# Adjacency product as 64-row tiles with one PSUM bank per graph, and attention-times-values with the two graphs alternating

## The chip, the cores and the metric

The kernel runs on one core of one Trainium2 chip. The metric is the device time of one execution in microseconds (us). The core has five engines that run their own instruction streams and meet at semaphores: TensorE (PE, matrix products into PSUM; its weight loads are listed apart, as PEld), VectorE (DVE), ScalarE (ACT), GpSimd (POOL) and SyncE (SP, which issues the transfers).

## What is computed

128 graphs of 64 nodes with 256 features pass through four layers; each layer's output is added to its input and normalised. The first layer is the one that the change touches most:

```python
for _ in range(3):                                   # STEPS
    a_in = jnp.einsum('nm,bmd->bnd', in_mat, h)      # in_mat and out_mat are both adj,
    a_out = jnp.einsum('nm,bmd->bnd', out_mat, h)    # so one product serves
    z = sigmoid(_lin(av, w3_w, w3_b) + _lin(h, u3_w, u3_b))
    r = sigmoid(_lin(av, w4_w, w4_b) + _lin(h, u3_w, u3_b))
    hv = tanh(_lin(av, w5_w, w5_b) + _lin(r * h, u5_w, u5_b))
    h = (1.0 - z) * h + z * hv
```

The second layer is an attention without softmax, weighted by the adjacency; the third is attention with 8 heads, masked by the adjacency, where `o = einsum('bhnm,bhmd->bhnd', attn, v)` is the product that the change also touches; the fourth is a graph attention with leaky ReLU.

## The kernel before

Sixteen groups of eight graphs go through one after the other. In a group, graphs lie in pairs: the 128 partitions hold two graphs of 64 nodes (b = 0, 1), and four such pairs (t = 0 to 3) lie side by side. Feature-major tiles such as `h`, `ah`, `al` are [128 features, 2 feature halves f, 512 tokens], and the 512 tokens run over t, then b, then node.

The work is cut into three streams. A is the first layer (psA, two PSUM banks), B the second and the attention of the third (psB, four banks), C the rest (psC, two banks). Every engine walks the same hand-written list `ORDER` (lines 36 to 54), in which the streams are interleaved and work on different groups at once: one pass of the list is one iteration, in which each stream does one group's worth of work. `whole_program` (line 256) runs iterations -3 to 0 unrolled, 1 to 12 as a loop and 13 to 15 unrolled, so the first and last ones have only some of the streams.

Stream A does three steps per group. One step is, in order: `neighbours` (the adjacency product), `gate_u`, `gate_r`, `gate_z`, `gate_w`, `gate_v` (weights times features), `update` on DVE, and `turn_h` (h back to token-major `h_tok`). Step 0 starts from `x_in` after `turn_x`. The three adjacency products of one group lie in three different surroundings of `ORDER`: step 0 behind `turn_x` and ahead of `turn_c`; step 1 between `relate` and `mix1`; step 2 between two of the `scores` chunks.

`neighbours` on PE (line 480) multiplies, for each feature half f and each pair t, `src[:, t, f half]` (the stationary operand, 128 tokens by 128 features) with the block-diagonal matrix `adjT_bd` (128 by 128, the two graphs' 64 by 64 blocks on the diagonal and zeros beside them). Bank f of psA takes the four results of half f. Behind bank f, ACT rounds it into `ah` (line 761) and DVE puts the remainder into `al` (line 957); `ah` plus `al` is the fp32 value as two fp32r numbers. `gate_u` (line 493) writes bank f again, so for each f it waits on `al_ready` f + 1 (line 497). Step 0 waits for h0_ready f + 1, the copy of bank f of the transposed x, since it writes into the same bank.

Every fp32 matmul stands in the trace as two records, each with its weight load; an fp32r matmul stands as one.

`attend` (line 654) multiplies transposed probabilities (128 by 64 stationary) with `vbd` (128 by 66 moving). The results of graph b land on partitions 64b to 64b + 63, that is in one half of PE's columns; the loops run t, then b, then the four r. `divide` on DVE waits for its end.

Of the kernel before, what the change touches and what calls it, by code (L numbers as in the profile page):

```python
# [22 lines left out]
ALU = mybir.AluOpType  # L23
# [3 lines left out]
P = 128  # L27
# [39 lines left out]
def gnn_kernel(nc, x, adj, w3, w3_b, u3, u3_b, w4, w4_b, w5, w5_b, u5, u5_b, Wq, Wk, Wv,  # L67
               w_qkv, w_proj, b_proj, ln_gamma, ln_beta, W, a, beta, out):
    BATCH, N, D = x.shape
    T = 4  # L70
    GT = T * P
    GROUPS = BATCH * N // GT
    H = D // P
    HD = D // HEADS
    R = P // HD
# [6 lines left out]
    with ExitStack() as ctx:  # L82
        def sb(name, shape, dt=F32):
            return ctx.enter_context(nc.sbuf_tensor(name, shape, dt))

        def sig(name, per=0):
            return Signal(ctx.enter_context(nc.semaphore(name)), per)


        psA = ctx.enter_context(nc.psum_tensor("psA", [P, 2, GT], F32))  # L90
# [20 lines left out]
        adjT_bd = sb("adjT_bd", [P, P])  # L111
# [10 lines left out]
        h = sb("h", [P, H, GT])  # L122
        hh, hl = sb("hh", [P, H, GT], F32R), sb("hl", [P, H, GT], F32R)
        ah, al = sb("ah", [P, H, GT], F32R), sb("al", [P, H, GT], F32R)
# [71 lines left out]
        h0_ready = sig("h0_ready", H)  # L196
        u_ready, u_copied, zsum_ready = (sig(n, STEPS * H) for n in ("u_ready", "u_copied", "zsum_ready"))
        hh_ready, hl_ready = sig("hh_ready", STEPS * H), sig("hl_ready", STEPS * H)
        aT_ready = sig("aT_ready", STEPS * H)
        ah_ready, al_ready = sig("ah_ready", STEPS * H), sig("al_ready", STEPS * H)  # L200
# [45 lines left out]

        pair0, pair1 = psB[:, 0:2, :], psB[:, 2:4, :]

        def run(chunks, i):

            for stream, name, n, late in ORDER:
                g = i + {"A": 3, "B": 2, "C": 1}[stream] - late
                if name in chunks and not (isinstance(g, int) and not 0 <= g < GROUPS):
                    chunks[name](g, n)

        def whole_program(eng, chunks):
            for i in range(-3, 1):
                run(chunks, i)
            with eng.Fori(1, GROUPS - 3) as g:
                run(chunks, g)  # L260
            for i in range(GROUPS - 3, GROUPS):
                run(chunks, i)
# [134 lines left out]
        def _(pe):  # L397
# [21 lines left out]
            for i in range(H):  # L419
                for c in range(H):  # L420
                    last = nc.tensor.matmul(psB[:, 3, i * D:(i + 1) * D], Wq_in[:, c, i * P:(i + 1) * P],
                                            Wk_in[:, c, :], start=(c == 0), stop=(c == H - 1))
# [7 lines left out]
            for i in range(H):  # L430
                for c in range(H):
                    last = nc.tensor.matmul(psA[:, 1, 2 * i:2 * i + 2], WT[:, c, i * P:(i + 1) * P],
                                            a_sb[:, :, c], start=(c == 0), stop=(c == H - 1))
# [44 lines left out]
                    last.then_inc(xT_ready.s, 1)  # L478

            def neighbours(g, step):  # L480
                src = x_in if step == 0 else h_tok
                if step > 0:
                    pe.wait_ge(htok_ready.s, htok_ready.at(g, 2 * step))
                for f in range(H):
                    if step == 0:
                        pe.wait_ge(h0_ready.s, h0_ready.at(g, f + 1))
                    for t in range(T):
                        last = nc.tensor.matmul(psA[:, f, t * P:(t + 1) * P],  # L488
                                                src[:, t, f * P:(f + 1) * P], adjT_bd[:, :],
                                                start=True, stop=True)  # L490
                    last.then_inc(aT_ready.s, 1)

            def gate_u(g, step):

# [159 lines left out]
            def attend(g, n):  # L654
                pe.wait_ge(probT_copied.s, probT_copied.at(g, R))
                for t in range(T):
                    for b in range(2):
                        for r in range(R):
                            last = nc.tensor.matmul(
                                psB[b * N:(b + 1) * N, t, r * H * (HD + 1):(r + 1) * H * (HD + 1)],  # L660
                                probsT[:, r, t * P + b * N:t * P + (b + 1) * N],
                                vbd[:, t, b, r, :, :].rearrange("p f d -> p (f d)"), start=True, stop=True)
                last.then_inc(heads_ready.s, 1)
# [29 lines left out]
            def mix3(g, n):  # L693
# [6 lines left out]

            whole_program(pe, dict(
                turn_x=turn_x, neighbours=neighbours, gate_u=gate_u, gate_r=gate_r, gate_z=gate_z, gate_w=gate_w, gate_v=gate_v, turn_h=turn_h,
                turn_y=turn_y, turn_c=turn_c, products_t=products_t, products_v=products_v, relate=relate,
                mix1=mix1, product_q=product_q, product_k=product_k, product_v=product_v, scores=scores,
                turn_probs=turn_probs, attend=attend, project=project, products_s=products_s, products_s2=products_s2,
                products_h=products_h, turn_att=turn_att, mix3=mix3))

        @block.scalar
        def _(act):
# [27 lines left out]
            for c in range(H):  # L737
                last = nc.scalar.copy(wa2h[:, c, :], wa32[:, c, 1:2].to_broadcast([P, P]))
# [17 lines left out]
                    nc.scalar.copy(hh[:, f, :], h[:, f, :]).then_inc(hh_ready.s, 1)  # L756

            def neighbours(g, step):
                for f in range(H):
                    act.wait_ge(aT_ready.s, aT_ready.at(g, step * H + f + 1))  # L760
                    nc.scalar.copy(ah[:, f, :], psA[:, f, :]).then_inc(ah_ready.s, 1)  # L761

            def gate_u(g, step):
                for f in range(H):
# [119 lines left out]
            def elu(g, n):  # L884
# [4 lines left out]

            whole_program(act, dict(  # L890
                turn_x=turn_x, neighbours=neighbours, gate_u=gate_u, gate_r=gate_r, gate_z=gate_z, gate_v=gate_v, update=update,
                turn_h=turn_h, normalise_x=normalise_x, normalise_y=normalise_y, normalise=normalise,
                turn_y=turn_y, turn_c=turn_c, products_t=products_t, products_v=products_v,
# [4 lines left out]
        def _(dve):  # L898
            f32 = lambda ap: ap.bitcast(F32)
            TT = nc.vector.tensor_tensor  # L900
# [23 lines left out]
            for b in range(2):  # L924
                rows = slice(b * N, (b + 1) * N)
# [26 lines left out]
                split_h(g, 0)  # L952

            def neighbours(g, step):
                for f in range(H):
                    dve.wait_ge(ah_ready.s, ah_ready.at(g, step * H + f + 1))
                    TT(al[:, f, :], psA[:, f, :], f32(ah[:, f, :]), ALU.subtract).then_inc(al_ready.s, 1)  # L957

            def gate_r(g, step):
                for f in range(H):  # L960
# [175 lines left out]
            def elu(g, n):  # L1136
# [6 lines left out]

            whole_program(dve, dict(
                turn_x=turn_x, neighbours=neighbours, gate_r=gate_r, gate_z=gate_z, update=update, turn_h=turn_h,
                stats_x=stats_x, stats_y=stats_y, stats=stats, turn_y=turn_y, turn_c=turn_c, products_t=products_t, relate=relate, mix1=mix1, residual1=residual1,
                softmax=softmax, divide=divide, project=project, residual2=residual2, logits3=logits3,
# [30 lines left out]
```

## Time and profile before

| | |
|---|---|
| three runs | 1733.64, 1725.94 and 1732.25 us, median 1732.25 |
| span of the profiled execution, first to last instruction | 1723.3 us |
| what a run has beyond the span | 2.6 to 10.3 us if the runs are set against this span; median 8.95 |
| PE busy | 1586.0 us (92%) |
| DVE, ACT, POOL busy | 1099.2 (64%), 848.9 (49%), 275.8 us (16%) |
| mean granted TensorE clock | 0.963 of full |

The profile prints the span only; no time of its own for the profiled execution stands beside it. PE's busy time says that records of PE cover the span, not that the array works at its peak: a record's end is modelled and records overlap. What a record costs is therefore read from the distance between two starts, or from a run of records as (length of the run less one record) over their number less one.

### The profile page before, as it was taken

The page shows a single profiled execution, that of the slowest core. Times are in us where ns is not written, and L with a number is a line of the kernel's source. Part 1 is how long each engine was busy: PE and PEld are TensorE (multiplying, and loading weights), DVE is VectorE, ACT ScalarE, POOL GpSimd, SP SyncE. Part 2 cuts the span into 40 slices and gives each one's busy share as a digit, 9 for nine tenths or more (in the row PEclk, how much of TensorE's full clock was granted, in tenths as well). Part 3 has the DMA queues.
Part 4 walks back from the last instruction along what each step waited for, and adds up shares of the span by engine and source line. Part 5 has one row for each costly group of instructions (what it writes and reads, how often), then busy time and mean ns, then how long its engine had stood idle before and what let it go on. Part 6 is the DMA issues. An engine that isn't in the chain of part 4 may idle for free.

```text
span 1723.3 us, 28989 instructions
## 1 busy us (share of the span) xinstructions
PE 1586.0 (92%) x11277; PEld 1301.9 (76%) x11277; DVE 1099.2 (64%) x2488; ACT 848.9 (49%) x1522; POOL 275.8 (16%) x287
## 2 busy tenths in 40 slices
PE   3889999999999999999999999999999999999754
PEld 3667787877888787877878787787878778787653
DVE  3444666748586675857577585757668575766553
ACT  3344545545454554545455455555555455544431
POOL 3001020202112020212112021211202121120211
PEclk9999999999999999999999999999999999999785
DMA  4000000000000000000000000000000000000000
GB/s 133 1 13 1 14 1 2 25 1 26 1 0 24 0 24 0 24 0 24 0 0 24 0 24 0 24 0 0 24 0 24 0 24 0 0 12 1 13 13 13
DMA packets 20888, 22.00 MB, mean 13 GB/s; under 512 B 1552, under 2 KB 19728, under 8 KB 20848
## 3 DMA queue, kind: packets, MB, share of 16 engines
q1 hardware_dynamic: 20224, 21.04, 3.8%
q0 software_dynamic: 624, 0.40, 0.1%
q8 instruction: 28, 0.46, 0.1%
q14 instruction: 12, 0.10, 0.0%
HBM read 13.05 MB, written 8.39 MB: 12 GB/s over the span
## 4 chain that ended last, share of the span: by engine, by line
PE 72%; DVE 16%; ACT 7%; issue 3%; POOL 1%; SPq 1%; DMA 1%; DVEq 0%; ACTq 0%; POOLq 0%
PE psA L450 32%; PE psC L465 6%; PE psB L450 5%; PE psB L465 5%; PE psA L530 5%; PE psA L488 4%; DVE th L977 3%; DVE h L980 3%; DVE th L974 3%; PE psB L591 2%; ACT vbd L858 2%; PE psB L549 2%; PE psC L697 2%; PE psB L602 2%; PE psB L649 1%
## 5 line engine op out<-in xcount | busy, mean ns | idle before, releaser
L974 DVE TENSOR_TENSOR th<-th,h 128x512 f32<-128x512 f32 x96 | 66.1, 688 | 202.8 <-ACT th L784 202.8
L530 PE MATMUL psA<-tr,u5t 128*128 128x512 f32 x384 | 172.6, 592 | 0.0
L390 POOL TENSOR_TENSOR pre<-pre,y 128x512 f32<-128x512 f32 x32 | 41.8, 1323 | 704.2 <-DVE pre L1142 704.2
L784 ACT ACTIVATE th<-psA,bias_h 128x512 f32<-128x512 f32 x96 | 66.0, 687 | 150.9 <-PE psA L530 150.5
L530 PEld LDWEIGHTS psA<-tr,u5t 128*128 128x128 f32 x384 | 71.7, 190 | 71.9 <-issue 69.0
L766 ACT COPY tz<-psA 128x512 f32<-128x512 f32 x96 | 56.1, 584 | 95.8 <-PE psA L450 95.8
L962 DVE SCALAR_TENSOR_TENSOR tr<-tr,h 128x512 f32<-128x512 f32 x96 | 65.2, 690 | 52.6 <-ACT tr L772 52.5
L756 ACT CAST hh<-h 128x512 fp32r<-128x512 f32 x96 | 58.1, 623 | 77.3 <-DVE h L980 77.3
L488 PE MATMUL psA<-adjT_bd,h_tok 128*128 128x128 f32 x512 | 70.9, 296 | 27.4 <-ACT h_tok L797 27.4
L450 PE MATMUL psA<-hh,u3h 128*128 128x512 f32 x192 | 81.4, 424 | 12.7 <-DVE al L957 11.6
L772 ACT ACTIVATE tr<-psA,bias_r 128x512 f32<-128x512 f32 x96 | 65.8, 686 | 54.0 <-PE psA L450 53.9
L778 ACT ACTIVATE tz<-tz,bias_z 128x512 f32<-128x512 f32 x96 | 69.0, 720 | 45.3 <-DVE tz L968 43.5
L1025 DVE TENSOR_TENSOR yTl<-psB,yTh 128x512 fp32r<-128x512 f32 x64 | 41.9, 688 | 75.5 <-ACT yTh L821 75.5
L802 ACT ACTIVATE y<-pre,ln_nbC,ln_rsC 128x256 f32<-128x256 f32 x128 | 66.6, 594 | 44.2 <-POOL ln_nbC L357 44.2
L488 PEld LDWEIGHTS psA<-adjT_bd,h_tok 128*128 128x128 f32 x512 | 65.4, 207 | 29.9 <-ACT h_tok L797 29.9
L968 DVE TENSOR_TENSOR tz<-psA,tz 128x512 f32<-128x512 f32 x96 | 66.3, 690 | 31.9 <-PE psA L450 30.6
L353 POOL TENSOR_TENSOR ln_rsC<-ln_veC,minus_half 128x4 f32<-128x4 f32 x48 | 48.7, 1014 | 234.6 <-DVE ln_nmC L1010 234.6
L957 DVE TENSOR_TENSOR al<-psA,ah 128x512 fp32r<-128x512 f32 x96 | 63.5, 685 | 29.5 <-ACT ah L761 29.3
L450 PE MATMUL psA<-ah,w5h 128*128 128x512 f32 x192 | 82.0, 427 | 0.0
L949 DVE TENSOR_TENSOR hl<-h,hh 128x512 fp32r<-128x512 f32 x96 | 74.6, 790 | 9.3 <-ACT hh L756 6.7
L450 PE MATMUL psA<-ah,w5l 128*128 128x512 f32 x192 | 78.5, 409 | 0.0
L450 PE MATMUL psA<-ah,w3h 128*128 128x512 f32 x192 | 78.3, 408 | 0.0
(240 smaller groups left out, 4736.2 us busy)
## 6 DMA issues: line engine op xcount, KB each, us to landing
x_in<-in_x_dram SPq DMA_DIRECT2D x16, 512.0 KB, 4.0
out_dram<-y SPq DMA_DIRECT2D x16, 512.0 KB, 3.2
probs<-in_L_gnn_w_w_dram SPq DMA_DIRECT2D x2, 512.0 KB, 5.8
y<-in_L_gnn_w_qkv_dram SPq DMA_DIRECT2D x2, 384.0 KB, 9.8
probsT<-in_L_gnn_u_w_dram SPq DMA_DIRECT2D x2, 256.0 KB, 5.8
probsT<-in_L_gnn_w_w_dram SPq DMA_DIRECT2D x1, 512.0 KB, 8.0
tz<-in_L_gnn_Wv_dram SPq DMA_DIRECT2D x1, 256.0 KB, 8.4
tr<-in_L_gnn_Wq_dram SPq DMA_DIRECT2D x1, 256.0 KB, 8.1
```

Source lines behind the costliest of these rows:

```text
L450: last = nc.tensor.matmul(out, w_[:, c, cols], x_[:, c, :], start=start and n == 0, stop=stop and n == 3 * H - 1, skip_group_check=reopened)
L465: last = nc.tensor.matmul(out, x_[:, c, rows], w_[:, c, cols], start=n == 0, stop=n == 3 * H - 1)
L488: last = nc.tensor.matmul(psA[:, f, t * P:(t + 1) * P], src[:, t, f * P:(f + 1) * P], adjT_bd[:, :], start=True, stop=True)
L530: last = nc.tensor.matmul(dst, u5t[:, c, cols], rh[:, c, :], start=False, stop=(c == H - 1))
L772: nc.scalar.activation(tr[:, f, :], psA[:, f, :], ACT.Tanh, bias=bias_r[:, f:f + 1], scale=0.5).then_inc(tr_ready.s, 1)
L778: nc.scalar.activation(tz[:, f, :], tz[:, f, :], ACT.Tanh, bias=bias_z[:, f:f + 1], scale=0.5).then_inc(tz_ready.s, 1)
L784: nc.scalar.activation(th[:, f, :], psA[:, f, :], ACT.Tanh, bias=bias_h[:, f:f + 1]).then_inc(th_ready.s, 1)
L802: nc.scalar.activation(dst[:, t, :], src[:, t, :], ACT.Identity, bias=ln_nb[s][:, t:t + 1], scale=ln_rs[s][:, t:t + 1]).then_inc(ln_out[s] ...
L949: TT(hl[:, f, :], h[:, f, :], f32(hh[:, f, :]), ALU.subtract).then_inc(hl_ready.s, 1)
L962: nc.vector.scalar_tensor_tensor(out=rh[:, f, :], in0=tr[:, f, :], scalar=1.0, in1=h[:, f, :], op0=ALU.add, op1=ALU.mult).then_inc(rh_read ...
L968: TT(tz[:, f, :], psA[:, f, :], tz[:, f, :], ALU.add).then_inc(zsum_ready.s, 1)
L974: TT(th[:, f, :], th[:, f, :], h[:, f, :], ALU.subtract).then_inc(d_ready.s, 1)
```

## The change

The adjacency product no longer uses the zeros of the block-diagonal matrix. For each f and t it is issued twice, once per graph: 64 rows of `src` (stationary 64 by 128) with that graph's 64 by 64 block (moving, 64 columns). So a step has 16 matmuls of 64 columns where it had 8 of 128. Bank b of psA now holds graph b, with eight pieces (f, t) of 64 columns; the semaphore `aT_ready` is raised by the last two matmuls of the step, one per bank. ACT and DVE still do two instructions each of 128 x 512, now one per graph; they read a bank straight and write `ah` and `al` in runs of 64 elements (helper functions `by_graph` and `of_graph`). Step 0 waits for both halves of h0_ready before its first matmul. In `attend`, the loops over b and r change places.

```diff
+        def by_graph(b):
+            return psA[:, b, :].rearrange("p (a n) -> p a n", n=N)
+
+        def of_graph(buf, b):
+            return buf[:, :, :].rearrange("p h (t b n) -> p (h t) b n", t=T, b=2)[:, :, b, :]
...
             def neighbours(g, step):
...
                 if step > 0:
                     pe.wait_ge(htok_ready.s, htok_ready.at(g, 2 * step))
-                for f in range(H):
-                    if step == 0:
-                        pe.wait_ge(h0_ready.s, h0_ready.at(g, f + 1))
+                else:
+                    pe.wait_ge(h0_ready.s, h0_ready.at(g, H))
+                for f in range(H):
                     for t in range(T):
-                        last = nc.tensor.matmul(psA[:, f, t * P:(t + 1) * P],
-                                                src[:, t, f * P:(f + 1) * P], adjT_bd[:, :],
-                                                start=True, stop=True)
-                    last.then_inc(aT_ready.s, 1)
+                        for b in range(2):
+                            rows = slice(b * N, (b + 1) * N)
+                            last = nc.tensor.matmul(psA[:, b, (f * T + t) * N:(f * T + t + 1) * N],
+                                                    src[rows, t, f * P:(f + 1) * P], adjT_bd[rows, rows],
+                                                    start=True, stop=True)
+                            if f == H - 1 and t == T - 1:
+                                last.then_inc(aT_ready.s, 1)
...
             def attend(g, n):
                 pe.wait_ge(probT_copied.s, probT_copied.at(g, R))
                 for t in range(T):
-                    for b in range(2):
-                        for r in range(R):
+                    for r in range(R):
+                        for b in range(2):
...
             def neighbours(g, step):
-                for f in range(H):
-                    act.wait_ge(aT_ready.s, aT_ready.at(g, step * H + f + 1))
-                    nc.scalar.copy(ah[:, f, :], psA[:, f, :]).then_inc(ah_ready.s, 1)
+                for b in range(2):
+                    act.wait_ge(aT_ready.s, aT_ready.at(g, step * H + b + 1))
+                    nc.scalar.copy(of_graph(ah, b), by_graph(b)).then_inc(ah_ready.s, 1)
...
             def neighbours(g, step):
-                for f in range(H):
-                    dve.wait_ge(ah_ready.s, ah_ready.at(g, step * H + f + 1))
-                    TT(al[:, f, :], psA[:, f, :], f32(ah[:, f, :]), ALU.subtract).then_inc(al_ready.s, 1)
+                for b in range(2):
+                    dve.wait_ge(ah_ready.s, ah_ready.at(g, step * H + b + 1))
+                    TT(of_graph(al, b), by_graph(b), f32(of_graph(ah, b)), ALU.subtract).then_inc(al_ready.s, 1)
```

PE's queue at the head of the loop, where step 2 lies between two chunks of scores, with the semaphores that a row waits for. Before:

```order
L638 MATMUL psB<-rel,v 64x64 x16
L483 ISA
L488 MATMUL psA<-adjT_bd,h_tok 128x128 [waits htok_ready]
L488 MATMUL psA<-adjT_bd,h_tok 128x128 x7
L638 MATMUL psB<-rel,v 64x64 x16
L497 ISA
L450 MATMUL psA<-hh,u3h 128x512 [waits hh_ready,al_ready]
```

The same place with the change:

```order
L648 MATMUL psB<-rel,v 64x64 x16
L490 ISA
L497 MATMUL psA<-adjT_bd,h_tok 128x64 [waits htok_ready]
L497 MATMUL psA<-adjT_bd,h_tok 128x64 x15
L648 MATMUL psB<-rel,v 64x64 x16
L507 ISA
L456 MATMUL psA<-hh,u3h 128x512 [waits hh_ready,al_ready]
```

Eight matmuls have become sixteen of half the columns; the neighbours in the queue and what they wait for are the same.

PE's queue from the transposes of x to those of the attention's output, where step 0 lies. Before:

```order
L476 MATMUL psA<-ident,x_in 128x128 [waits pre1_ready]
L476 MATMUL psA<-ident,x_in 128x128 x7
L486 ISA
L488 MATMUL psA<-adjT_bd,x_in 128x128 [waits h0_ready]
L488 MATMUL psA<-adjT_bd,x_in 128x128 x3
L486 REGISTER_ALU
L488 MATMUL psA<-adjT_bd,x_in 128x128 [waits h0_ready]
L488 MATMUL psA<-adjT_bd,x_in 128x128 x3
L549 MATMUL psC<-ident,o_tok 128x128 [waits o_ready,elu_ready]
```

The same place with the change:

```order
L482 MATMUL psA<-ident,x_in 128x128 [waits pre1_ready]
L482 MATMUL psA<-ident,x_in 128x128 x7
L492 ISA
L497 MATMUL psA<-adjT_bd,x_in 128x64 [waits h0_ready]
L497 MATMUL psA<-adjT_bd,x_in 128x64 x15
L559 MATMUL psC<-ident,o_tok 128x128 [waits o_ready,elu_ready]
```

The second wait on h0_ready is gone from the middle; the one at the head now waits for both copies.

## Rows read from the trace of the kernel before

**Rows 1.** The page: span and busy time.

```profile
span 1723.3 us, 28989 instructions
PE 1586.0 (92%) x11277; PEld 1301.9 (76%) x11277; DVE 1099.2 (64%) x2488; ACT 848.9 (49%) x1522; POOL 275.8 (16%) x287
```

**Rows 2.** The page: the chain of work that ended last, by line.

```profile
PE psA L450 32%; PE psC L465 6%; PE psB L450 5%; PE psB L465 5%; PE psA L530 5%; PE psA L488 4%; DVE th L977 3%; DVE h L980 3%; DVE th L974 3%; PE psB L591 2%; ACT vbd L858 2%; PE psB L549 2%; PE psC L697 2%; PE psB L602 2%; PE psB L649 1%
```

**Rows 3.** Groups by line and shape: busy us, mean ns, idle before.

```profile
L488 PE MATMUL psA<-adjT_bd,h_tok 128*128 128x128 f32 x512 | 70.9, 296 | 27.4 <-ACT h_tok L797 27.4
L659 PE MATMUL psB<-vbd,probsT 128*64 128x66 f32 x1024 | 43.5, 228 | 0.8 <-ACT probsT L869 0.8
L858 ACT COPY vbd<-psB 64x512 f32<-64x512 f32 x64 | 37.7, 590 | 37.3 <-PE psB L465 36.2
```

**Rows 4.** Timeline, step 2 (start us, us, engine, line): adjacency product to gate_u.

```profile
870.61 2.05 PE L488 MATMUL psA<-adjT_bd,h_tok 128*128 128x128 f32 x16 [1.78 <-ACT h_tok L797]
871.80 0.58 ACT L761 CAST ah<-psA 128x512 fp32r<-128x512 f32 x1 [1.25 <-PE psA L488]
872.42 0.69 DVE L957 TENSOR_TENSOR al<-psA,ah 128x512 fp32r<-128x512 f32 x1 [0.80 <-ACT ah L761]
872.59 0.49 PE L638 MATMUL psB<-rel,v 32*64 32x64 f32 x32
873.16 0.50 PE L450 MATMUL psA<-hh,u3h 128*128 128x512 f32 x1
```

**Rows 5.** Chain of waits in order of time, behind that place.

```profile
873.16 8.77 PE psA L450 x36
```

**Rows 6.** Timeline, eight records of 512 columns, and single records of two columns.

```profile
859.93 3.60 PE L530 MATMUL psA<-tr,u5t 128*128 128x512 f32 x8
842.32 0.25 PE L465 MATMUL psC<-wah,cTl 128*128 128x2 f32 x1
842.43 0.25 PE L465 MATMUL psC<-wah,cTh 128*128 128x2 f32 x1
```

**Rows 7.** Timeline, step 1: adjacency product to gate_u.

```profile
928.64 2.00 PE L488 MATMUL psA<-adjT_bd,h_tok 128*128 128x128 f32 x16
930.67 0.58 ACT L761 CAST ah<-psA 128x512 fp32r<-128x512 f32 x1 [0.31 <-PE psA L488]
931.29 1.28 DVE L957 TENSOR_TENSOR al<-psA,ah 128x512 fp32r<-128x512 f32 x2
933.01 0.48 PE L450 MATMUL psA<-hh,u3h 128*128 128x512 f32 x1
```

**Rows 8.** Timeline, step 0: attend to gate_u.

```profile
892.91 2.72 PE L659 MATMUL psB<-vbd,probsT 128*64 128x66 f32 x64
895.56 1.09 PE L476 MATMUL psA<-ident,x_in 128*128 128x128 f32 x8
896.25 1.07 ACT L747 COPY h<-psA 128x512 f32<-128x512 f32 x2 [2.40 <-PE psA L476]
897.97 2.04 DVE L949 TENSOR_TENSOR hl<-h,hh 128x512 fp32r<-128x512 f32 x2
899.94 1.27 DVE L957 TENSOR_TENSOR al<-psA,ah 128x512 fp32r<-128x512 f32 x2
900.67 0.50 PE L450 MATMUL psA<-hh,u3h 128*128 128x512 f32 x1 [0.86 <-DVE al L957]
```

**Rows 9.** Timeline, step 1 of the first group, at the lower clock.

```profile
59.51 3.65 PE L488 MATMUL psA<-adjT_bd,h_tok 128*128 128x128 f32 x16 [0.97 <-ACT h_tok L797]
61.62 0.58 ACT L761 CAST ah<-psA 128x512 fp32r<-128x512 f32 x1 [2.16 <-PE psA L488]
```

**Rows 10.** Timeline and stretches (with the granted clock), step 2 in two iterations.

```profile
1167.63 2.75 PE L488 MATMUL psA<-adjT_bd,h_tok 128*128 128x128 f32 x16 [1.78 <-ACT h_tok L797]
...
1167.00:1171.00 4.00, 3.37 (x49) 3.03 (x49) 2.20 (x6) 1.75 (x4) 0.00 (x0) 0.73 0.00 0
871.00:875.00 4.00, 3.91 (x55) 3.34 (x55) 2.97 (x6) 1.31 (x3) 0.00 (x0) 1.00 0.00 0
```

## Prediction

> **What bounds the kernel now.** The page first: PE is busy 92% of the 1723.3 us span, no other engine over 64% [rows 1], and in the chain of work that ended last the largest line is PE L450 with 32%; L488, the adjacency product, has 4%, and the three DVE lines of `update` 9% together [rows 2]. So PE bounds most stretches, but not all: before the adjacency product of h_tok PE stood idle for 27.4 us in all, until ACT had copied h_tok [rows 3]. A stage must therefore be read where it lies. The adjacency product lies in three surroundings, and I read the timeline at each: step 2 [rows 4], step 1 [rows 7], step 0 [rows 8].
>
> At step 2 the chain goes through everything that the change touches. PE starts L488 at 870.61 after an idle 1.78 us; ACT starts `ah` at 871.80, when bank 0 is full, though bank 1 is only half written; DVE starts `al` at 872.42; PE starts gate_u at 873.16 [rows 4]. In the chain in order of time the next 8.77 us are PE without a gap [rows 5], so what gate_u loses there moves the rest of the iteration. At step 1 PE is the bound: gate_u starts at 933.01, behind the mix1 matmuls, and `al`, begun at 931.29, has its first half by about 931.95 [rows 7]. At step 0 it is DVE: `hl` runs from 897.97 and `al` follows at 899.94 without a break, PE waits 0.86 us for it [rows 8].
>
> **How long sixteen half-size matmuls take.** This is the first question, and two rows answer it. A record of 512 fp32 columns follows its predecessor after (3.60 - 0.59)/7 = 0.43 us [rows 6], so 64 columns need about 0.054 us. But records that move only two columns still follow each other at 0.11 us (842.32, 842.43) [rows 6]: with 128 stationary columns the weight load sets the pace. Today's stage has that pace too, (2.00 - 0.27)/15 = 0.115 us [rows 7]. The change halves the moving columns, which were not the limit, and doubles the weight loads: 32 records, each again with 128 stationary columns, now of 64 rows. The nearest row on whether the two row halves work side by side is the scores chunk, 32 x 64 tiles: 32 records in 0.49 us, (0.49 - 0.22)/31 = 0.009 us each [rows 4], far below what one 64-column record needs alone. So loads in different rows do run side by side. Then each half has 16 records at 0.11 us, and the stage takes 1.8 us as before: a change that removes half the arithmetic removes no time. The bounds: 0.9 us if a load of 64 rows costs half (nothing in the rows excludes it, since no load here has 64 rows), and 3.6 us if loads of 128 columns cannot overlap. I take 1.8, by the two-column row.
>
> The Trainium skill (TensorE: Matmul & The Clock Gate, section LDWEIGHTS) says the same of a load, that its time goes with the columns and not with the rows. The Trainium skill (TensorEngine Tiling, section Theoretical Speedup) promises up to 2x where the contraction is 64 or less; by that rule the stage would take 0.9 us, and it is rival 1 below.
>
> **Step 2, the main term.** Bank 0 used to be full after half the stage; now both banks fill together and `aT_ready` rises at the end. The last record starts near 870.61 + 0.21 + 14 x 0.112 = 872.39 and ends some 0.22 us later, so `ah` starts at 872.63 instead of 871.80, 0.83 us later. Behind it hang ACT 0.58, DVE 0.69, and PE's gate_u, which waits for the first `al`: it starts at about 874.0. Nothing covers this: the scores chunk (0.49 us) already fitted into the gap. The second `al` comes 0.7 us after the first, while gate_u's first half takes 6 x 8.77/36 = 1.5 us [rows 5], so it does not bind. 16 groups x 0.83 = **+13.3 us**.
>
> **Step 1.** `ah` can start at 928.64 + 1.7 + 0.3 = 930.65 and `al` still at 931.29, since DVE is occupied until then; gate_u finds it ready, and the late bank costs nothing, with some 1 us to spare. What PE pays is the change of tile shape on both sides. The scores chunks show such an edge: L638 starts 0.2 us after the last L488 record, against 0.11 within the stage. Two edges at 0.09 us, x16 = **+3 us**; bounds 0 and 0.4 us each time (0 to 6 us). At steps 0 and 2 such an edge falls into idle time of PE.
>
> **Step 0 and attend.** Waiting for both copies of x delays the start by one copy, 0.5 us, and the late bank adds 0.5 us to `ah`. Against that, `attend` shrinks. It takes 2.72 us for 64 records [rows 8], 0.043 each; a lone 66-column record needs 0.055, so the column halves already overlap in part. Alternating graphs, two at a time, 32 x 0.057 + 0.2 = 2.0 us, 0.7 less. PE starts turn_x that much earlier, which pays for the copy: `ah` at about 898.75, its first half ready at 899.35, and `al` still at 899.94, because DVE is at `hl` until then. So in the loop both are worth **0**: attend's cover is DVE's own queue (`elu`, `divide`, `hl`). If that cover were gone, attend would be worth 11 us. In the last iteration, where it stands bare, it gives back 0.7 us: **-1 us** with the one before.
>
> **The first groups.** In the first iterations other streams are missing, and the clock is at 1.2 GHz in part: the stage takes 3.65 us, and `ah` starts 2.1 us after it [rows 9]; now it would start 3.7 us after. `al` then comes at 64.5 instead of 62.9, and gate_u, until now at 63.15, waits 1.35. The same half stage counts 0.7 more than in the loop at step 2 of the first two groups; step 0 of the first group loses a copy and half a stage, 2.1 us, that of the second about 1. Together **+5.5 us**, bounds 2 and 8.
>
> **Copies in runs of 64.** ACT's `vbd` copy, which writes runs of 32, takes 590 ns for 512 elements on 64 partitions [rows 3], the plain `ah` 0.58 us. So **0**; if 30 ns more each on the path of step 2, 1 us.
>
> Sum: 13.3 + 3 + 0 - 1 + 5.5 = +20.8 us. Against the span, 1723.3 becomes 1744; against the median of the runs shown, 1732.25, **1753 us**, 1.2% slower. The median lies 8.95 us above that span, and I keep the distance.
>
> **Rivals.** (1) *The tiles pay off*: a 64-row load takes half, the stage 0.9 us. Then step 2 gains nothing (`ah` at 870.61 + 0.21 + 14 x 0.056 + 0.22 = 871.8, as now), step 1 gains 0.85 - 0.15 us of PE time, 11 us in all, attend 1: **1720 us**. It decides from a stage below about 1.3 us. For it: no row has a 64-row load. Against it: the 32-row loads of the scores never show a pace per tile under 0.05 us for 64 columns, so rows do not seem to help. (2) *Loads in the two row halves take turns*: the stage 3.6 us; step 2 loses 0.83 + 1.8, step 1 1.8 + 0.2, step 0 about 1.1, 5.7 x 16 + 5: **1829 us**. Against it speaks the scores chunk, 0.009 us per record. (3) *The clock*: in two iterations the granted clock fell to 1.2 GHz just behind this idle place: 0.73 on average over 4 us against 1.00 elsewhere, and the stage took 2.75 us [rows 10]. Such a drop costs about 1.5 us. Now PE waits 0.8 us longer there. If most of the thirteen full iterations drop, 10 x 1.5 on top: **1768 us**. (4) *Nothing to see*: a load somewhat cheaper by fewer rows (0.08 us) gives +5 at step 2, -7 at step 1, and +3 at the start: 1733.
>
> **How the numbers follow.** My forecast 0.60, rival 1 0.13, rival 2 0.06, rival 3 0.13, rival 4 0.08. The range leaves out rivals 1 and 2 (0.19) and holds the rest with the bounds of the terms: 1733 to 1772. No change means within 0.5%, 8.7 us, about what a measurement of this kernel can tell. Faster is rival 1: 0.13. Same is rival 4 and the low edge of the forecast: 0.13. Slower: 0.74.
>
> **What would show it.** Right: the adjacency product has twice the records in the same 1.8 us; at step 2 `ah` starts 2.0 us after PE instead of 1.2, and PE's idle time before gate_u grows by 0.8 us; attend takes 2.0 us while DVE's `al` at step 0 does not move; the distance from one iteration's step 2 to the next grows by about 1 us. Wrong: a stage near 0.9 us (rival 1) or 3.6 us (rival 2), or a gate_u at step 2 that starts as early as before; more stretches at 1.2 GHz behind step 2 would be rival 3.

## The result, and the profile after

The change makes the kernel slower: a median of 1787.12 us (1785.51 to 1788.74, 4 runs) against 1729.89 us for the kernel before (now 4 runs, 1725.94 to 1733.64), a ratio of 1.0325 with a 95% interval of 1.0301 to 1.0350. The forecast was 1.012 and a range that ends at 1772 us: the direction was right, the size was not.

The page of the changed kernel, span, busy time and the granted clock in 40 slices:

```profile
span 1783.7 us, 30513 instructions
...
PE 1619.9 (91%) x12045; PEld 1325.7 (74%) x12045; DVE 1097.6 (62%) x2488; ACT 845.1 (47%) x1522; POOL 276.0 (15%) x287
...
PEclk8879898999999999999999999999999999999785
```

Against [rows 1], DVE, ACT and POOL do the same work in the same time; the span is 60.4 us longer and PE's busy time 34 us. The mean granted clock fell from 0.963 to 0.933. Since the clock has two levels, 2.4 and 1.2 GHz, that is (1 - 0.963) x 2 x 1723 = 128 us at the lower one before, and (1 - 0.933) x 2 x 1784 = 239 us now. The spans differ by 60.4 us and the medians by 57.2; everything that follows stretch by stretch compares one execution of each kernel.

The timeline at step 2 of one iteration (start us, us, engine, line), the answer to [rows 4]:

```profile
806.54 2.00 PE L497 MATMUL psA<-adjT_bd,h_tok 64*128 64x64 f32 x32 [1.79 <-ACT h_tok L807]
808.57 1.07 ACT L771 CAST ah<-psA 128x512 fp32r<-128x512 f32 x2 [2.08 <-PE psA L497]
809.19 1.29 DVE L967 TENSOR_TENSOR al<-psA,ah 128x512 fp32r<-128x512 f32 x2 [1.64 <-ACT ah L771]
809.93 0.79 PE L456 MATMUL psA<-hh,u3h 128*128 128x512 f32 x1 [0.98 <-DVE al L967]
810.53 0.63 PE L456 MATMUL psA<-hh,u3l 128*128 128x512 f32 x1
810.95 0.63 PE L456 MATMUL psA<-hl,u3h 128*128 128x512 f32 x1
...
812.96 0.39 PE L456 MATMUL psA<-hh,u3l 128*128 128x512 f32 x1
813.19 0.39 PE L456 MATMUL psA<-hl,u3h 128*128 128x512 f32 x1
```

32 records take 2.00 us where 16 took 2.05 us: half the columns, and next to no time gained. `ah` starts 2.03 us after the product instead of 1.19, gate_u 3.39 us after it instead of 2.55. Then comes what the forecast did not have: the records of gate_u follow each other at 0.42 us here, and at 0.23 us a few records later (8.77/36 = 0.24 in [rows 5]). The granted clock from 809.5 to 810.5 us is 0.50, its lower level.

Steps 1 and 0 of the changed kernel, timeline, the answers to [rows 7, 8]:

```profile
866.34 0.28 PE L601 MATMUL psB<-tTh,yTl 128*128 128x128 f32 x1
866.54 2.00 PE L497 MATMUL psA<-adjT_bd,h_tok 64*128 64x64 f32 x32
868.47 1.99 PE L612 MATMUL psB<-v,rel 128*128 128x256 f32 x8
871.12 0.48 PE L456 MATMUL psA<-hh,u3h 128*128 128x512 f32 x1
...
830.83 2.10 PE L669 MATMUL psB<-vbd,probsT 128*64 128x66 f32 x64
834.67 2.00 PE L497 MATMUL psA<-adjT_bd,x_in 64*128 64x64 f32 x32 [0.73 <-ACT h L757]
838.58 0.50 PE L456 MATMUL psA<-hh,u3h 128*128 128x512 f32 x1 [0.88 <-DVE al L967]
```

Before, the last record ahead of step 1's product and the first behind it:

```profile
928.53 0.27 PE L591 MATMUL psB<-tTh,yTl 128*128 128x128 f32 x1
930.48 1.89 PE L602 MATMUL psB<-v,rel 128*128 128x256 f32 x8
```

At step 1, gate_u comes 4.58 us after the product's start instead of 4.37. Of these 0.21 us, 0.09 lie at the edge behind the product (866.54 to 868.47 is 1.93 us, 928.64 to 930.48 was 1.84) and most of the rest in the mix1 matmuls right behind it. The edge ahead lies before the product's start and comes on top: 866.34 to 866.54 is 0.20 us, where 928.53 to 928.64 was 0.11. In all, step 1 costs 0.30 us. At step 0, from attend's start to gate_u's it is 7.75 us instead of 7.76, though attend itself takes 2.10 instead of 2.72.

Where the 60.4 us lie is shown by three stretches of each execution: from 30 us to step 2 of the third group, the thirteen iterations from there to step 2 of the last group, and the rest. The columns are the length, the busy us of PE, PEld, DVE, ACT and POOL, the granted clock, and the DMA's share and GB/s. Before:

```profile
30.00:272.15 242.15, 218.63 (x1342) 173.61 (x1342) 127.03 (x260) 109.98 (x194) 19.96 (x19) 0.95 0.02 7
272.15:1566.05 1293.90, 1252.66 (x9126) 1031.54 (x9126) 882.84 (x2003) 679.70 (x1222) 214.66 (x208) 0.99 0.03 10
1566.05:1723.30 157.25, 106.39 (x764) 88.99 (x764) 82.63 (x218) 52.00 (x95) 26.89 (x28) 0.77 0.03 11
```

The changed kernel:

```profile
30.00:291.73 261.73, 230.72 (x1471) 182.65 (x1471) 126.07 (x259) 108.78 (x193) 20.00 (x19) 0.88 0.02 7
291.73:1623.56 1331.83, 1273.82 (x9750) 1045.97 (x9751) 881.99 (x2003) 676.97 (x1222) 214.88 (x208) 0.96 0.03 10
1623.56:1783.70 160.14, 107.54 (x780) 89.79 (x780) 82.35 (x218) 51.73 (x95) 26.91 (x28) 0.75 0.03 11
```

The start takes 19.6 us more, with the clock at 0.88 instead of 0.95; the thirteen iterations 37.9 us more, with 0.96 instead of 0.99; the end 2.9 us. The delays read above, 0.84 us at step 2 and 0.30 at step 1, explain at most 13 x 1.14 = 14.8 us of the 37.9. Where the clock falls is told by the ten us that begin 2 us after each start of step 2's product. In the changed kernel the mean granted clock there is 0.66 to 0.83 in all thirteen iterations; before it is 0.87 in two and 1.00 in eleven. The question for the chip was how much of the rest this is, and what brings it about.

### The profile page after: what moved, and what is told of

Its sections match the earlier page's. It is cut to its first block, busy times and chain, and to the rows that moved or that the text cites. A ratio compares the mean times of both kernels' runs of the same rounds, so it can differ in the third digit from the quotient of the medians.

```text
span 1783.7 us, 30513 instructions
## 1 busy us (share of the span) xinstructions
PE 1619.9 (91%) x12045; PEld 1325.7 (74%) x12045; DVE 1097.6 (62%) x2488; ACT 845.1 (47%) x1522; POOL 276.0 (15%) x287
## 4 chain that ended last, share of the span: by engine, by line
PE 72%; DVE 16%; ACT 7%; issue 3%; POOL 1%; DMA 1%; SPq 1%; DVEq 0%; ACTq 0%; POOLq 0%
PE psA L456 33%; PE psC L471 6%; PE psB L456 5%; PE psB L471 5%; PE psA L540 5%; PE psA L497 5%; DVE th L987 3%; DVE h L990 3%; DVE th L984 3%; PE psB L601 2%; ACT vbd L868 2%; PE psB L559 2%; PE psC L707 2%; PE psB L612 2%; PE psB L659 1%
## 5 line engine op out<-in xcount | busy, mean ns | idle before, releaser
L456 PE MATMUL psA<-hh,u3h 128*128 128x512 f32 x192 | 96.8, 504 | 30.2 <-DVE al L967 30.2
L497 PE MATMUL psA<-adjT_bd,h_tok 64*128 64x64 f32 x1024 | 71.3, 294 | 27.2 <-ACT h_tok L807 27.2
L456 PE MATMUL psA<-hh,u3l 128*128 128x512 f32 x192 | 89.9, 468 | 0.0
L456 PE MATMUL psA<-hl,u3h 128*128 128x512 f32 x192 | 89.4, 466 | 0.0
L497 PEld LDWEIGHTS psA<-adjT_bd,h_tok 64*128 64x128 f32 x1024 | 66.4, 205 | 30.9 <-ACT h_tok L807 29.8
L771 ACT CAST ah<-psA 128x512 fp32r<-128x512 f32 x96 | 51.5, 589 | 78.4 <-PE psA L497 78.4
## 6 DMA issues: line engine op xcount, KB each, us to landing
y<-in_L_gnn_w_qkv_dram SPq DMA_DIRECT2D x2, 384.0 KB, 10.5
```

What stands on the lines that cost most here:

```text
L456: last = nc.tensor.matmul(out, w_[:, c, cols], x_[:, c, :], start=start and n == 0, stop=stop and n == 3 * H - 1, skip_group_check=reopened)
L497: last = nc.tensor.matmul(psA[:, b, (f * T + t) * N:(f * T + t + 1) * N], src[rows, t, f * P:(f + 1) * P], adjT_bd[rows, rows], start=True ...
```

## The experiments

Two theories stood against each other at first, and a third was formed on the first four runs. Theory 1: the clock falls because PE waits longer behind the product. Theory 2: it falls because the product itself keeps less of the array at work. Theory 3: it takes both together. All ratios are to the kernel before on the same chip, with 95% intervals.

**Late signal alone.** The old matmuls, with both signals at the end:

```diff
                     for t in range(T):
...
-                    last.then_inc(aT_ready.s, 1)
+                        if f == H - 1 and t >= T - 2:
+                            last.then_inc(aT_ready.s, 1)
```

> The old 128 x 128 matmuls in the old layout, but both signals to ACT rise with the last two matmuls, as in the change: only the later start of ah, no tiles. Theory 1 (the clock falls because PE waits 0.83 us longer behind the product at step 2): granted clock near 0.93 as in the change, some 45 us over the kernel before. Theory 2 (it falls because the product in half tiles keeps less of the array at work): clock near 0.96 as before, only the delay itself, 13 us in the loop and some 4 at the start, so +15 to +20 us.

Measured: 0.9991 (0.9971 to 1.0012), clock 0.967 (0.964 to 0.969 in its ten runs, 0.954 to 0.963 in the nineteen of the kernel before). The timeline at step 2 shows the delay, `ah` 1.87 us and gate_u 3.23 us after the product, 0.68 us later than before:

```profile
878.83 2.05 PE L488 MATMUL psA<-adjT_bd,h_tok 128*128 128x128 f32 x16 [1.79 <-ACT h_tok L798]
880.70 1.07 ACT L762 CAST ah<-psA 128x512 fp32r<-128x512 f32 x2 [1.92 <-PE psA L488]
882.06 0.50 PE L450 MATMUL psA<-hh,u3h 128*128 128x512 f32 x1 [0.76 <-DVE al L958]
```

and the stretch of the thirteen iterations shows why it is not seen in the time:

```profile
281.87:1571.92 1290.05, 1240.28 (x9126) 1022.67 (x9126) 880.96 (x2003) 676.18 (x1222) 215.04 (x208) 1.00 0.03 10
```

They take 1290.05 us, 3.9 less than before, at a clock that rounds to 1.00 instead of 0.99. 13 x 0.68 = 9 us of delay stand against low-clock time that this execution did not have. The start is another matter: it takes 251.87 us against 242.15, so that this execution as a whole is 5.6 us longer than that of the kernel before, and only the medians are level. Theory 1 falls: the wait alone does not take the clock. The bare price that theory 2 expected, +15 to +20 us, is missed as well; in the loop, a delay of under a microsecond per iteration was made up by the few stretches at 1.2 GHz that the kernel before has and this one mostly has not. Where these fall is a matter of how the iterations happen to line up; the runs of the kernel before spread over 1723.86 to 1738.26 us here; whether for the same reason was not tried.

**Half the columns alone.** Each matmul moves only the first graph's 64 columns; the results of the second graph of every pair are left out.

```diff
-                        last = nc.tensor.matmul(psA[:, f, t * P:(t + 1) * P],
-                                                src[:, t, f * P:(f + 1) * P], adjT_bd[:, :],
+                        last = nc.tensor.matmul(psA[:, f, t * P:t * P + N],
+                                                src[:, t, f * P:(f + 1) * P], adjT_bd[:, 0:N],
```

> The old layout, signals and 128-row loads, but each adjacency matmul moves 64 columns instead of 128; the results of the second graph of every pair are left out. If the weight load sets the pace, the stage keeps its 1.7 to 1.8 us from first to last record start. Theory 1: no delay, so clock near 0.96 and the time of before within 5 us. Theory 2: the array moves half the columns as in the change, clock near 0.93 and +25 to +40 us though nothing starts later.

Measured: 1.0096 (1.0065 to 1.0126), clock 0.946 (0.944 to 0.948 in its four runs). The timeline at step 2:

```profile
687.81 2.00 PE L488 MATMUL psA<-adjT_bd,h_tok 128*128 128x64 f32 x16 [1.79 <-ACT h_tok L797]
688.95 0.59 ACT L761 CAST ah<-psA 128x512 fp32r<-128x512 f32 x1 [1.19 <-PE psA L488]
```

Sixteen records that move 64 columns take 2.00 us, those that move 128 take 2.05: the weight load sets the pace. Nothing starts later (`ah` after 1.14 us), and yet the kernel is 1% slower, only by the clock. That is in the direction of theory 2, but a third of what it needs.

**Attend alone.**

```diff
                 for t in range(T):
-                    for b in range(2):
-                        for r in range(R):
+                    for r in range(R):
+                        for b in range(2):
```

> Only the loops of attend change places. Both theories: attend 2.0 us instead of 2.7, covered by DVE's queue in the loop; the time of before less 1 us, no change that can be measured (-3 to +1).

Measured: 0.9985 (0.9964 to 1.0006), clock 0.965. No change that can be measured, as expected.

**The adjacency product alone.** The change without the lines above.

> The change without the new order in attend. At step 0 turn_x starts 0.7 us later than in the change, so ah too, and al comes some 0.1 us late or not at all: the time of the change plus 0 to 5 us (1.033 times before or a little more), clock near 0.93.

Measured: 1.0358 (1.0322 to 1.0395), clock 0.932. All of the loss is in the adjacency product. Its ratio lies 0.3% above the change's, but the intervals overlap, and one run of its four, 1798.20 us, makes most of the distance: the medians are 1789.62 and 1787.12 us.

**Half the columns and the late signal**, the edits of the first two together, again without the second graph's results:

> Both parts of the change's effect on PE without its tiles: 64 moving columns per adjacency matmul (the second graph's results left out) and both signals with the last two matmuls. Theory 3 (the clock falls where a product that moves few columns and a longer wait behind it come together, each alone giving less): granted clock near 0.93 and some 3% over the kernel before, as in the change. Theory 2 (few columns alone): as with half columns alone plus the bare delay, 1.010 + 0.005 = 1.015. If it stays at 1.015, what is missing is the work in 64-row tiles itself.

Measured: 1.0319 (1.0291 to 1.0348), clock 0.932: the change's ratio and its clock, without a single 64-row tile. Together the two cost 55 us, alone -2 and +17. Theory 3 holds: the effect of both is more than the sum of the two, and the shape of the tiles is not needed for the loss.

**Filling PE's idle time with scores.** In the change, the scores chunks around the product of step 2 are computed several times:

```diff
-                for f in range(H):
+                for f in [f for _ in range({2: 6, 3: 4}.get(n, 1)) for f in range(H)]:
```

> The change, with PE's two idle places around the product of step 2 filled: the scores chunk ahead of it is computed six times instead of once, the one behind it four times (the same values into the same places). If the clock is the cause of what goes beyond the tiles and the delay, it comes back to 0.95 to 0.97 and the time to 1745 to 1755 us. If something else costs the time, the clock does not matter and it stays at 1787 or gets longer.

Measured: 1.1027 (1.0989 to 1.1064), clock 0.911, far above either expectation. The added work brought a cost of its own. The waits of PE and the instruction queue in the page:

```profile
PE psB L648 <- issue: 89.2, 38, 3.3
...
q8 instruction: 150, 2.46, 0.5%
```

PE waited 89.2 us for nothing but its own instructions, and instruction loading rose from 0.46 MB before to 2.46 MB. With 128 extra matmuls per iteration the loop's instructions were loaded again in every iteration; from which length on is not known. So this run does not decide about the clock.

**The same filling in the kernel before**, the chunk ahead of the product only, with the new order in attend:

```diff
-                for f in range(H):
+                for f in [f for _ in range({2: 6, 3: 1}.get(n, 1)) for f in range(H)]:
```

> The kernel before with the new order in attend, and the scores chunk ahead of the product of step 2 computed six times. The kernel before has only two drops of the clock at this place and five elsewhere, 1.5 us each: if filling prevents the two, -3 us and -1 for attend, 1726 to 1729 against 1731.9, not to be told from no change with certainty. More than +5 us would say that the filling delays the product.

Measured: 1.0039 (1.0021 to 1.0056), +7 us, where 3 to 6 us less was expected. The product was not delayed in the iteration read: it starts 2.27 us after the scores chunk (866.72, 868.99), as before (868.34, 870.61). What the profiled execution shows is the same stall in small, 5.7 us in four waits, in the row of the scores in the groups by line:

```profile
L638 PE MATMUL psB<-rel,v 32*64 32x64 f32 x4608 | 60.7, 231 | 8.3 <-issue 5.7 <-ACT vbd L858 2.6
```

Before, that row has 2.6 us, all of it behind `vbd`. That the stall makes most of the 7 us in the other runs too is likely, but not shown.

**Tiles at step 1 only.**

```diff
+                if step != 1:
+                    for f in range(H):
+                        if step == 0:
+                            pe.wait_ge(h0_ready.s, h0_ready.at(g, f + 1))
+                        for t in range(T):
+                            last = nc.tensor.matmul(psA[:, f, t * P:(t + 1) * P], ...
+                        last.then_inc(aT_ready.s, 1)
+                    return
```

> The change at step 1 only, where PE stands idle neither before nor after the product; the old product at steps 0 and 2. Attend in the new order. If the clock falls only where idle time lies beside the product: clock near 0.96, +3 us for the two changes of tile shape and -1 for attend, 1.001 times before. If tiles lower the clock anywhere, 1.01 or more, with stretches at 1.2 GHz behind step 1.

Measured: 1.0012 (0.9995 to 1.0028), clock 0.964. Where PE is busy on both sides of the product the tiles cost no clock. The place decides. An iteration without low clock takes 98.83 us (474.03 to 572.86) against 98.56 before (671.99 to 770.55), which is the 0.3 us of step 1 read above.

**Filling with few, wide matmuls.** In the change, behind the scores chunk ahead of the product of step 2, and ahead of the one behind it:

```diff
+                if n == T - 1:
+                    for k in range(4):
+                        nc.tensor.matmul(psB[:, k % 4, n * H * N:(n + 1) * H * N], ident[:, :], adjT_bd[:, :],
+                                         start=True, stop=True)
...
+                if n == T - 2:
+                    for k in range(7):
+                        nc.tensor.matmul(psB[:, k % 4, (n + 1) * H * N:(n + 2) * H * N], ident[:, :], adjT_bd[:, :],
+                                         start=True, stop=True)
```

> The change, with seven extra matmuls of 128 x 128 by 128 columns behind the scores chunk that lies ahead of the product of step 2, and four behind the product, into columns that the next scores chunk overwrites. They add 11 instructions to the loop, where the repeated chunks added 128, so PE should not wait for instructions. If the clock is the cause of the 36 us beyond the tiles and the delay: clock 0.95 to 0.97, 1745 to 1757 us (1.010 to 1.017). If it is not: 1787 or more (1.033).

Measured: 1.0132 (1.0082 to 1.0181), 1749.86 us, clock 0.961, within the range expected if the clock is the cause.

**Only the seven ahead**, the second hunk above:

> As the last, with the seven ahead of the product alone. If the idle 1.8 us ahead of the product is what the clock needs, nearly all of it comes back, 1.010 to 1.02; if the idle time behind it matters as much, about half, 1.02 to 1.028.

Measured: 1.0118 (1.0068 to 1.0167), 1746.64 us, clock 0.961. The timeline at step 2 and the three stretches:

```profile
787.17 0.49 PE L652 MATMUL psB<-rel,v 32*64 32x64 f32 x32
787.59 1.83 PE L657 MATMUL psB<-adjT_bd,ident 128*128 128x128 f32 x14
789.45 2.00 PE L497 MATMUL psA<-adjT_bd,h_tok 64*128 64x64 f32 x32
791.38 0.49 PE L652 MATMUL psB<-rel,v 32*64 32x64 f32 x32
792.85 0.51 PE L456 MATMUL psA<-hh,u3h 128*128 128x512 f32 x1 [0.98 <-DVE al L975]
793.19 0.39 PE L456 MATMUL psA<-hh,u3l 128*128 128x512 f32 x1
793.42 0.39 PE L456 MATMUL psA<-hl,u3h 128*128 128x512 f32 x1
```

```profile
30.00:290.75 260.75, 231.14 (x1507) 183.60 (x1506) 127.10 (x260) 110.33 (x195) 19.97 (x19) 0.90 0.02 7
290.75:1588.11 1297.36, 1260.41 (x9932) 1038.61 (x9932) 881.90 (x2003) 677.91 (x1222) 214.98 (x208) 1.00 0.03 10
1588.11:1744.80 156.69, 106.48 (x794) 89.04 (x794) 82.43 (x218) 51.94 (x95) 26.94 (x28) 0.77 0.03 11
```

gate_u still starts 3.40 us after the product, so the delay is all there; its records follow at 0.34 and then at 0.23 us, and the thirteen iterations take 1297.36 us at clock 1.00 instead of 1331.83 at 0.96. Seven useless matmuls win back 34.5 us. The start stays at 260.75 us and 0.90, since the filling first runs at 189.2 us, ahead of the second group's step 2; the products before that have none.

Two iterations without low clock show what the change costs beside the clock, the kernel before first, then this one:

```profile
671.99:770.55 98.56, 95.38 (x702) 78.42 (x702) 67.86 (x155) 52.27 (x94) 16.53 (x16) 1.00 0.04 11
690.02:789.45 99.43, 96.59 (x765) 79.62 (x765) 67.81 (x155) 52.15 (x94) 16.54 (x16) 1.00 0.03 11
```

That is 0.87 us, less than the 1.14 of the delays, so the loop's 37.9 us are 11 to 15 us of delay and 23 to 27 us of clock. The filling won back more, 34.5 us, as it also removes drops that the kernel before has.

**Only the four behind**, the first hunk:

> As before, with the four behind the product alone, where the change adds its 0.84 us of idle time. If only the added idle time takes the clock, as the pair late signal and half columns with late signal suggests, this alone brings the time to that of half columns alone plus the delay, 1.015 to 1.02; if not, 1.025 to 1.033.

Measured: 1.0317 (1.0266 to 1.0368), clock 0.939, in the second of the two ranges expected. The timeline at step 2:

```profile
801.53 1.95 PE L645 MATMUL psB<-adjT_bd,ident 128*128 128x128 f32 x8
804.07 0.80 PE L456 MATMUL psA<-hh,u3h 128*128 128x512 f32 x1
```

Filling the time behind the product, where the change adds its wait, gives no time back. It is not a clean test of that idle time, though. The clock is already falling when the filling runs (0.68 over 801 to 803 us), the four matmuls then take 1.95 us where they took 1.16 in the run with both fillings, and gate_u starts 4.47 us after the product (799.60) instead of 3.39. The clock itself gains a little, 0.939 against 0.931 to 0.933 in the change's runs, and the delay takes it away again. Shown is that filling the idle 1.8 us ahead, which the kernel before has too, suffices; whether idle time behind counts as well is not.

**A version meant to beat both**: the kernel before, attend in the new order, the seven ahead.

> The kernel before with the new order in attend and seven extra matmuls ahead of the product of step 2, meant as a version better than both. No drop of the clock at step 2, the others as before: 0.997 to 1.001 of before.

Measured: 0.9970 (0.9939 to 1.0001), 1722.17 us. It is the lowest ratio of all, and its interval just reaches 1: not told from no change.

**Where the clock falls in each run.** One profiled execution each: the start and the thirteen iterations in us, cut as above, and in how many of the thirteen the mean clock is below 1.00 over the ten us that begin 2 us after the start of step 2's product.

| kernel | start | thirteen iterations | clock falls behind step 2 |
|---|---|---|---|
| before | 242.15 | 1293.90 | 2 of 13 |
| late signal | 251.87 | 1290.05 | 1 |
| half the columns | 252.62 | 1309.22 | 11 |
| both | 258.19 | 1328.77 | 13 |
| the change | 261.73 | 1331.83 | 13 |
| the change, tiles at step 1 only | 246.37 | 1294.01 | 0 |
| the change, seven ahead | 260.75 | 1297.36 | 0 |
| the change, four behind | 258.30 | 1331.01 | 11 |
| before, seven ahead | 239.75 | 1288.83 | 0 |

Half the columns alone bring the drops. The late signal makes them longer rather than more frequent: over the thirteen stretches of ten us the mean clock is 0.83 with half the columns and 0.71 with both.

## Why the prediction was wrong

Direction and place were right, and the terms of the loop other than the clock are close to what was read. **The stage**: forecast 1.8 us against bounds of 0.9 and 3.6; it kept its length, at the pace of the weight load, which half the columns alone shows a second time. The 64-row loads of 128 columns went at (2.00 - 0.27)/31 = 0.056 us per record for two row halves, 0.11 each, like loads of 128 rows. The Trainium skill (TensorE: Matmul & The Clock Gate, LDWEIGHTS) says that a load's time goes with its columns and not with its rows, and the trace agrees. The factor of up to 2 of the Trainium skill (TensorEngine Tiling, Theoretical Speedup) was not there, 2.00 us against 2.05. **Step 2**: +0.83 forecast, +0.84 read; the sum as written gives 872.61 and so +0.81. **Step 1**: two edges of 0.09 forecast, and two of 0.09 read, but 0.1 us more in the matmuls behind, 0.30 in all. **Step 0 and attend**: 0 forecast, -0.01 us read, attend 2.10 us against 2.0.

Two things failed. First, the sum was made *with the clock as it was*, and the clock was kept for a rival with a chance of 0.13 and a price of 1.5 us in ten iterations, the one read from the two drops in the trace of before [rows 10]. It was the deciding term: 23 to 27 us of the 37.9 in the loop, and it stood in the sum as nothing. The rival's own size, 15 us, was too small in both factors. Ten drops were taken where all thirteen iterations have one, and a drop was taken for one length, while the changed kernel's are longer: in the iteration at 701.21 the clock over 704 to 708 us is 0.50 and over the next four 0.70, where before it is 1.00 [rows 10].

```profile
704.00:708.00 4.00, 3.40 (x8) 2.72 (x9) 4.00 (x7) 0.75 (x2) 0.00 (x0) 0.50 0.00 0
708.00:712.00 4.00, 4.00 (x14) 3.11 (x14) 0.73 (x2) 2.03 (x5) 0.00 (x0) 0.70 0.00 0
```

And only the 0.8 us of added idle time were held against the clock; that the product moves half the columns in the same time was used for the stage's length and not for the clock, though the first alone left the loop's clock at 1.00, the second alone took it to 0.97, and the two together to 0.96 as in the change.

Second, **the first groups** were put at +5.5 us (2 to 8), and the start took 19.6 us more. The direct part was there: in the first stage gate_u came 41.52 - 36.45 = 5.07 us after the product instead of 39.60 - 36.12 = 3.48, and 1.9 us later in all, where 2.1 was forecast. Before, then the changed kernel, with the stretch from 36 to 44 us of each:

```profile
36.12 3.40 PE L488 MATMUL psA<-adjT_bd,x_in 128*128 128x128 f32 x16
39.60 0.50 PE L450 MATMUL psA<-hh,u3h 128*128 128x512 f32 x1
36.00:44.00 8.00, 7.93 (x37) 6.81 (x36) 2.68 (x4) 4.03 (x8) 0.00 (x0) 0.81 0.24 68
```

```profile
36.45 3.68 PE L497 MATMUL psA<-adjT_bd,x_in 64*128 64x64 f32 x32 [0.67 <-ACT h L757]
41.52 0.80 PE L456 MATMUL psA<-hh,u3h 128*128 128x512 f32 x1 [1.39 <-DVE al L967]
...
42.54 0.63 PE L456 MATMUL psA<-hl,u3h 128*128 128x512 f32 x1
42.97 0.63 PE L456 MATMUL psA<-hh,u3h 128*128 128x512 f32 x1
36.00:44.00 8.00, 6.16 (x38) 5.50 (x39) 2.58 (x4) 2.50 (x5) 0.00 (x0) 0.50 0.22 68
```

The records behind it then ran at 0.43 us each instead of 0.23 (39.94 and 40.17 before), the clock over these 8 us is 0.50 instead of 0.81, and over the start 0.88 instead of 0.95. Half the columns alone, where no signal is late, lengthen the start by 10.5 us at a clock of 0.91, and the late signal alone by 9.7 at 0.93. So the clock costs time there too; how much of the 19.6 us it is stays open, since no run filled the idle time of the first group.

The forecast of 1.012 is by chance the ratio of the change with the filling ahead, 1.0118: there the start costs 18.6 us, the loop 3.5 and the end -0.6, instead of 5.5, 16 and -1. The loop's 3.5 are the delays less the low-clock time of before.

What stays open: why the late signal, which costs nothing alone, takes half the columns from 1.0096 to 1.0319. The runs show that it makes the drops longer; the way in which idle time and few columns add up was not resolved.

## What to carry to other kernels

In this kernel, matmuls whose weight load took longer than their moving columns gained nothing from fewer columns or from 64-row tiles: compare the pace of records that move almost nothing before counting arithmetic. Two results that used to come one after the other and now come together put the whole stage ahead of the first reader, and that is the price of one bank per tile. And a change that leaves PE with few columns per load next to a place where it is idle must be priced with the clock at its lower level for what follows. Work of no use in the idle place ahead, a few instructions and not many, shows whether a loss is the clock; compare it with the kernel before, filled in the same way, since the filling can also remove low-clock time that was there already.

## What the runs showed of the hardware

- Moving 64 or 128 fp32 columns behind a load of 128 stationary columns took nearly the same, 2.00 and 2.05 us for 16 records. Two row halves with 16 records each took 2.00 us together.
- A change of tile shape in a dense stretch cost 0.09 us at each edge, and some 0.1 us more in the matmuls behind it (step 1: 0.30 us in all). The Trainium skill (TensorEngine Tiling, Key Properties) says that a change of the tiling mode drains the engine; the gap at both edges agrees with that.
- The clock depended on more than idle time: with the same idle time, half the moving columns took it from 0.954 to 0.963 (the runs of the kernel before on that chip) to 0.944 to 0.948, and with 0.68 us more wait to 0.930 to 0.932, while that wait alone left it at 0.964 to 0.969.
- Alternating between the two column halves took attend's 64 records from 2.72 to 2.10 us.
- Behind seven matmuls of 128 columns in the idle 1.8 us ahead of the product, the clock fell in none of the thirteen iterations, without them in all thirteen.
- A loop with 128 more matmuls loaded its instructions again in every iteration, 2.46 MB instead of 0.46 MB, and PE stood still for 89.2 us.
